# One decoder layer: three transposes of the middle block share the PSUM area of the quantisations, the feed-forward keeps its own PSUM banks, and six products per sequence run on VectorE

## What was changed

- The transposes of the keys, of the average and of the normed `x` go through `two` instead of `pair`, in the turns that the quantisations leave; `pair` is left to the feed-forward's output alone. ScalarE and VectorE read the four chunks of each from `two`.
- The output of the feed-forward of a sequence (`ffn_out`) is read from `pair` one period later than before.
- Six products of 128 x 1024 floats per sequence move from GpSimd to VectorE: the sum of the convolution's taps (two halves), `dt` times `b` (two halves), keys times values, and the average's quotient. In the convolution, VectorE adds the third tap to the first and the fourth to the second, and then the two sums.
- The order of the steps changes on all engines: the mixer's first products of sequence `b+1` (DT) start the period of `b` instead of ending the one before; `state` and the sums of the average (`wkv`, in two parts) lie between the two scales of the convolution.

The diff, cut to its core (the same moves in the prologues are left out):

```diff
-        pair_full = [sig(f"pair_full{i}", 4) for i in range(2)]
+        pair_full = [sig(f"pair_full{i}") for i in range(2)]
+        w_full = sig("w_full", 3)
...
-        hi_done, lo_done = sig("hi_done", 2), sig("lo_done", 2)
+        hi_done, lo_done = sig("hi_done"), sig("lo_done")
...
-            def conv(b, half):
-                c = slice(4 * half, 4 * half + 4)
-                wait(pool, tap0_done, b, 4 * half + 4)
-                wait(pool, tapm_done, b, 4 * half + 4)
-                g.tensor_tensor(xc[:, c], xc[:, c], z[:, c], ALU.add).then_inc(tap1_done.sem, 1)
-            def dt_b(b, half):
-                s = slice(4 * half, 4 * half + 4)
-                wait(pool, dt_done, b, half + 1)
-                wait(pool, bc_done, b, half + 1)
-                g.tensor_tensor(u[:, s], u[:, s], z[:, s], ALU.mult).then_inc(u_done.sem, 1)
...
-            def values(b):
-                wait(pool, ek_done, b)
-                wait(pool, v_in, b)
-                wait(pool, t2_done, b - 1)
-                g.tensor_tensor(ekv, ek, v, ALU.mult).then_inc(ekv_done.sem, 1)
-            def average(b):
-                wait(pool, rd_done, b)
-                wait(pool, num_done, b)
-                g.tensor_tensor(ekv, ekv, ek, ALU.mult).then_inc(q_done.sem, 1)
-                wait_apart(pool, pool_held, q_done, b)
-                g.tensor_copy(ekv[:, :, 0:1], v[:, :, 0:1]).then_inc(y0_done.sem, 1)
...
             def keys(b):
+                wait(act, w_full, b, 1)
+                wait(act, q_done, b - 1)
                 for m in range(KD):
-                    wait(act, pair_full[m // 2], b, 1)
-                    if m == 0:
-                        wait(act, q_done, b - 1)
-                    s.activation(ek[:, m], pair[m // 2][:, (m % 2) * T:(m % 2 + 1) * T], ACT.Exp,
+                    s.activation(ek[:, m], two[:, m * T:(m + 1) * T], ACT.Exp,
                                  bias=kb[:, m:m + 1]).then_inc(ek_done.sem, 1)
...
             def x2_high(b):
-                for i in range(2):
-                    wait(act, pair_full[i], b, 3)
-                    if i == 0:
-                        wait(act, hid_full, b - 1)
-                    s.activation(hi[:, 2 * i:2 * i + 2], pair[i][:].rearrange("p (c t) -> p c t", c=2), ACT.Copy,
-                                 scale=X_SCALE).then_inc(hi_done.sem, 1)
+                wait(act, w_full, b, 3)
+                wait(act, hid_full, b - 1)
+                s.activation(hi, two[:].rearrange("p (c t) -> p c t", c=KD), ACT.Copy, scale=X_SCALE).then_inc(hi_done.sem, 1)
             def gelu(b, q):
...
+                at(x_squares, b + 2)
                 at(softplus_exp, b + 1, 0)
-                at(x_squares, b + 2)
                 at(softplus_exp, b + 1, 1)
                 at(softplus_log, b + 1, 0)
                 at(softplus_log, b + 1, 1)
+                at(y_rounded, b, 0)
                 at(alpha, b + 1, 0)
+                at(x2_high, b - 1)
                 at(alpha, b + 1, 1)
-                at(y_rounded, b, 0)
-                at(x2_high, b - 1)
+                at(y_rounded, b, 1)
                 at(gelu, b - 1, 0)
-                at(y_rounded, b, 1)
+                at(y_channels, b, 0)
+                at(x_transposed, b + 2)
                 at(gelu, b - 1, 1)
-                at(y_channels, b, 0)
-                at(gelu, b - 1, 2)
                 at(y_channels, b, 1)
                 at(sum_abs, b + 1, 0)
-                at(x_transposed, b + 2)
+                at(gelu, b - 1, 2)
+                at(sum_abs, b + 1, 1)
+                at(tanh, b + 1)
                 at(gelu, b - 1, 3)
-                at(sum_abs, b + 1, 1)
                 at(conv_tap, b + 2, 0)
-                at(tanh, b + 1)
                 at(conv_tap, b + 2, 1)
                 at(gelu, b - 1, 4)
                 at(gelu, b - 1, 5)
                 at(gelu, b - 1, 6)
                 at(gelu, b - 1, 7)
+                at(keys, b)
+                at(conv_rounded, b + 2, 0)
                 at(silu, b + 1, 0)
                 at(silu, b + 1, 1)
-                at(keys, b)
-                at(conv_rounded, b + 2, 0)
                 at(conv_rounded, b + 2, 1)
                 at(conv_channels, b + 2, 0)
...
             def conv(b, half):
-                for k in range(2, TAPS):
-                    for j in range(4):
-                        m = 4 * half + j
-                        if k == 2:
-                            wait(dve, tap1_done, b, half + 1)
-                        else:
-                            wait(dve, taps_done, b, 8 * half + 4 * (k - 3) + j + 1)
-                        t.scalar_tensor_tensor(xc[:, m], xp[:, m, k:k + T], pcol("cw", TAPS * m + k), xc[:, m],
-                                               ALU.mult, ALU.add).then_inc(taps_done.sem, 1)
+                c = slice(4 * half, 4 * half + 4)
+                for m in range(4 * half, 4 * half + 4):
+                    wait(dve, tap0_done, b, m + 1)
+                    t.scalar_tensor_tensor(xc[:, m], xp[:, m, 2:2 + T], pcol("cw", TAPS * m + 2), xc[:, m],
+                                           ALU.mult, ALU.add).then_inc(taps_done.sem, 1)
+                for m in range(4 * half, 4 * half + 4):
+                    wait(dve, tapm_done, b, m + 1)
+                    t.scalar_tensor_tensor(z[:, m], xp[:, m, 3:3 + T], pcol("cw", TAPS * m + 3), z[:, m],
+                                           ALU.mult, ALU.add).then_inc(taps_done.sem, 1)
+                wait(dve, taps_done, b, 8 * half + 8)
+                t.tensor_tensor(xc[:, c], xc[:, c], z[:, c], ALU.add).then_inc(tap1_done.sem, 1)
             def conv_scales(b, i):
...
+            def dt_b(b, half):
+                s = slice(4 * half, 4 * half + 4)
+                wait(dve, dt_done, b, half + 1)
+                wait(dve, bc_done, b, half + 1)
+                t.tensor_tensor(u[:, s], u[:, s], z[:, s], ALU.mult).then_inc(u_done.sem, 1)
             def state(b, half):
                 s = slice(4 * half, 4 * half + 4)
...
                 t.tensor_tensor(cy[:, s], cy[:, s], u[:, s], ALU.mult).then_inc(yy_done.sem, 1)
+            def values(b):
+                wait(dve, ek_done, b)
+                wait(dve, v_in, b)
+                wait(dve, t2_done, b - 1)
+                t.tensor_tensor(ekv, ek, v, ALU.mult).then_inc(ekv_done.sem, 1)
+            def average(b):
+                wait(dve, rd_done, b)
+                wait(dve, num_done, b)
+                t.tensor_tensor(ekv, ekv, ek, ALU.mult).then_inc(q_done.sem, 1)
+                wait(dve, q_done, b)
+                t.tensor_copy(ekv[:, :, 0:1], v[:, :, 0:1]).then_inc(y0_done.sem, 1)
             def recurrence(b, half):
...
                     wait(dve, sb_done, b, m + 1)
                     t.scalar_tensor_tensor(ek[:, m], ek[:, m], eu[:, m:m + 1], sum_b[:, m, 0:T], ALU.mult, ALU.add)\
                         .then_inc(den_done.sem, 1)
+            def wkv_above(b):
                 for m in range(KD):
                     w = ew[:, m:m + 1].broadcast_to([P, T])
                     t.tensor_tensor_scan(sum_a[:, m, 1:T + 1], w, ekv[:, m], initial=0.0, op0=ALU.mult, op1=ALU.add)\
...
                 for i in range(TT):
-                    wait(dve, pair_full[i], b, 2)
                     if i == 0:
+                        wait(dve, w_full, b, 2)
                         wait(dve, x1_done, b)
-                    t.tensor_tensor(x1[:, i], x1[:, i], pair[i][:], ALU.add).then_inc(t2_done.sem, 1)
+                    t.tensor_tensor(x1[:, i], x1[:, i], two[:, i * D:(i + 1) * D], ALU.add).then_inc(t2_done.sem, 1)
                 statistics(b, x1, bn2, mv2, (t2_done, 0), st2_done, ag2_done)
             def mixed_norm(b):
...
             def x2_low(b):
-                for i in range(2):
-                    wait(dve, hi_done, b, i + 1)
-                    s = slice(2 * i, 2 * i + 2)
-                    t.scalar_tensor_tensor(lo[:, s], pair[i][:].rearrange("p (c t) -> p c t", c=2), X_SCALE, hi[:, s],
-                                           ALU.mult, ALU.subtract).then_inc(lo_done.sem, 1)
+                wait(dve, hi_done, b)
+                t.scalar_tensor_tensor(lo, two[:].rearrange("p (c t) -> p c t", c=KD), X_SCALE, hi, ALU.mult, ALU.subtract).then_inc(lo_done.sem, 1)
             def ffn_out(b):
                 for i in range(TT):
-                    wait(dve, pair_full[i], b, 4)
+                    wait(dve, pair_full[i], b)
                     if i == 0:
                         wait(dve, hl_done, b)
                     t.scalar_tensor_tensor(y[:, i], pair[i][:], a2_scale, b2_b[:], ALU.mult, ALU.add).then_inc(y_done.sem, 1)
...
+                wkv_above(0)
             def body(b):
+                at(x_maximum, b + 2)
+                at(product_out, b + 1, DT_OUT, 0)
+                at(product_out, b + 1, DT_OUT, 1)
+                at(average, b - 1)
+                at(product_out, b + 1, B_OUT, 0)
```

(150 more changed lines are left out.)

## The program it belongs to

```python
def forward(x, norm_w, input_proj_w, conv_w, conv_b, x_proj_w, dt_proj_w, A_log, out_proj_w):
    h = rmsnorm(x, norm_w)
    xp = bitlinear(h, input_proj_w)
    xc = depthwise_conv1d(xp, conv_w, conv_b, d_conv // 2)
    ...
    dt = jnp.clip(jax.nn.softplus(bitlinear(xc, dt_proj_w)), 0.001, 1.0)
    bc = bitlinear(xc, x_proj_w)
    b_t = jnp.clip(bc[..., :inner], -5.0, 5.0)
    c_t = jnp.clip(bc[..., inner:], -5.0, 5.0)
    alpha = jnp.exp(jnp.clip(dt * A, -10.0, 0.0))
    prefix = jnp.cumprod(alpha, axis=1)
    ...
    g = dt * b_t / prefix_shift
    hseq = prefix * jnp.cumsum(g, axis=1)
    y = hseq * jnp.tanh(c_t)
    y = jnp.nan_to_num(y, nan=0.0, posinf=0.0, neginf=0.0)
    y = jax.nn.silu(y)
    out = bitlinear(y, out_proj_w)
    return residual + out
...
x = _layernorm(x + _L0_attn_ref(x, L0_attn_norm_w, L0_attn_input_proj_w, L0_attn_conv_w, L0_attn_conv_b, L0_attn_x_proj_w, L0_attn_dt_proj_w, L0_attn_A_log, L0_attn_out_proj_w), axis=-1)
x = _layernorm(x + _L0_xattn_ref(8, 256, 512, L0_xattn_time_decay, L0_xattn_time_first, x, ctx_2048), axis=-1)
x = _layernorm(x + _L0_ffn_ref(x, L0_ffn_W1, L0_ffn_b1, L0_ffn_W2, L0_ffn_b2), axis=-1)
```

## The kernel as it stood

| | before |
|---|---|
| time, median of 3 (lowest to highest) | 1119.77 us (1118.74 to 1120.25) |
| the profiled execution: its time, its span | 1119.4 us, 1117.5 us |
| PE busy (matmul) | 644.3 us, 58% |
| VectorE (DVE) busy | 783.8 us, 70% |
| ScalarE (ACT) busy | 655.1 us, 59% |
| GpSimd (POOL) busy | 264.7 us, 24% |
| chain that ended last | DVE 34%, PE 27%, ACT 18%, issue 15%, POOL 3%, DMA 2% |

### One profiled run, no edit

The page is one execution under the profiler, slowest core; times in us unless marked ns, Lnnn a source line. Parts: engine busy times, 40 slices in busy tenths (PEclk is TensorE's granted clock), DMA queues, the critical chain, the costliest instruction groups (busy, mean ns, idle before and its releaser), DMA issues.

```text
span 1117.5 us, 12553 instructions
## 1 busy us (share of the span) xinstructions
PE 644.3 (58%) x4298; PEld 480.8 (43%) x4298; DVE 783.8 (70%) x1226; ACT 655.1 (59%) x925; POOL 264.7 (24%) x207
## 2 busy tenths in 40 slices
PE   0213442427427875886788478937875992773800
PEld 0112331315326744664675266526644851542500
DVE  0836699968877796879688877987796886124155
ACT  7767745374427573675568475737674772453533
POOL 1200001002023240424144232414141322131211
PEclk9955686557858995999699788969996995795955
DMA  9501512001001100200020002001000100113025
GB/s 361 223 0 46 199 58 94 1 0 57 1 0 37 40 3 18 77 1 20 1 76 1 19 1 75 0 19 57 0 19 0 58 1 19 57 50 138 20 101 199
DMA packets 18398, 59.88 MB, mean 54 GB/s; under 512 B 1712, under 2 KB 1712, under 8 KB 15280
## 3 DMA queue, kind: packets, MB, share of 16 engines
q1 hardware_dynamic: 18352, 59.29, 14.4%
HBM read 46.70 MB, written 12.58 MB: 53 GB/s over the span
## 4 chain that ended last, share of the span: by engine, by line
DVE 34%; PE 27%; ACT 18%; issue 15%; POOL 3%; DMA 2%; DVEq 0%; SPq 0%; ACTq 0%; POOLq 0%
PE big L1368 8%; PE hid L1509 6%; DVE work L1013 4%; PE pair L1519 3%; DVE work L1084 3%; ACT work L578 3%; DVE work L1061 3%; PE two L1419 2%; DVE work L1077 2%; PE two L1409 2%; DVE work L1041 2%; DVE work L942 2%; PE two L1457 2%; ACT work L647 2%; DVE sm L1021 1%
## 5 line engine op out<-in xcount | busy, mean ns | idle before, releaser
L1509 PE MATMUL hid<-work,w_late 128*128 128x256 f16 x1024 | 132.1, 286 | 18.1 <-DVE work L1170 12.0
L472 POOL TENSOR_TENSOR work<-work 128x512 f16<-128x512 f32 x64 | 88.5, 1383 | 223.4 <-ACT work L763 221.5
L1368 PE MATMUL big<-work,w_x 128*128 128x256 bf16 x1024 | 125.3, 284 | 4.3 <-DVE work L1041 4.3
L1519 PE MATMUL pair<-w_late,work 128*128 128x512 f16 x512 | 120.9, 381 | 8.4 <-POOL work L472 8.4
L1509 PEld LDWEIGHTS hid<-work,w_late 128*128 128x128 f16 x1024 | 104.0, 103 | 44.9 <-ACT work L753 8.9
L1368 PEld LDWEIGHTS big<-work,w_x 128*128 128x128 fp8e4 x1024 | 104.6, 102 | 20.5 <-issue 4.8
L1041 DVE TENSOR_TENSOR work<-big,work 128x512 f32<-128x512 f32 x96 | 64.4, 686 | 65.5 <-PE big L1368 65.0
L753 ACT ACTIVATE work<-hid,pk,sc 128x256 f32<-128x256 f32 x128 | 67.4, 557 | 60.0 <-PE hid L1509 60.0
L1368 PE MATMUL big<-work,w_dt 128*128 128x256 bf16 x512 | 74.2, 318 | 5.6 <-issue 5.6
L1013 DVE SCALAR_TENSOR_TENSOR work<-work,pk 128x256 f32<-128x256 f32 x128 | 72.4, 635 | 7.0 <-POOL work L459 7.0
L1519 PEld LDWEIGHTS pair<-w_late,work 128*128 128x128 f16 x512 | 49.6, 98 | 62.0 <-POOL work L472 13.9
(11 more groups left out here) (182 smaller groups left out, 1569.2 us busy)
## 6 DMA issues: line engine op xcount, KB each, us to landing
work<-x SPq DMA_DIRECT2D x16, 512.0 KB, 5.4
work<-w SPq DMA_DIRECT2D x8, 1024.0 KB, 4.7
work<-wx SPq DMA_DIRECT2D x7, 1024.0 KB, 23.9
w_late<-wdt SPq DMA_DIRECT2D x4, 1024.0 KB, 13.7
work<-ctxt SPq DMA_DIRECT2D x8, 512.0 KB, 4.0
x_dram<-work SPq DMA_DIRECT2D x8, 512.0 KB, 3.0
y_dram<-work SPq DMA_DIRECT2D x16, 256.0 KB, 2.0
work<-x_dram SPq DMA_DIRECT2D x8, 512.0 KB, 5.9
```

Source lines behind the costliest of these rows:

```text
L472: g.tensor_tensor(hl[:, o], h[:, o], hh[:, o], ALU.subtract).then_inc(hl_done.sem, 1)
L1368: last = t.matmul(big[use % NB][:, j], w[:, k, n0 + j * P:n0 + (j + 1) * P], rhs[:, k], start=(k == 0), stop=(k == kn - 1))
L1509: last = t.matmul(hid[i][:], w1v[:, k, m * P:(m + 1) * P], part_[:, k], start=(k == 0 and n == 0), stop=(k == KD - 1 and n == 1))
L1519: last = t.matmul(pair[i][:], part_[:, o, i * P:(i + 1) * P], w2v[:, m], start=(m == 0 and n == 0), stop=(m == KH - 1 and n == 1))
```

## A guess before measuring

VectorE was taken to bound the steady part; -7.5 + 7.4 - 6.5 = -6.6 us per period, over about six full periods -40 us, gave 1080 us, range 1040 to 1128, faster with chance 0.74.

## Measured

Run time went up by 0.74%.

| | before | after |
|---|---|---|
| time, median | 1119.77 us | 1128.51 us (1127.27 to 1132.29, 5 runs) |
| ratio to before, 95% interval | | 1.0074 (1.0061 to 1.0086) |
| profiled span | 1117.5 us | 1125.7 us |
| VectorE busy | 783.8 us | 789.3 us |
| GpSimd busy | 264.7 us | 141.0 us |

A forecast was written before the change was run, and what follows sets the result against it.

The forecast's parts named there:

- VectorE bounds the steady part: Steady periods: VectorE sets the 104.2 us period and waits in few places, the longest waits being 11.0 us together.
- Six products cost 7.4 us per period, and the quiet on GpSimd gives 6.5 back: VectorE, per period: six products at 1.23 us add 7.4 us; three instructions no longer stretched by GpSimd's traffic return 6.5 us.
- 7.5 of 11.0 us of waits are filled: VectorE's longest waits per period: work moved there or taken off the chain fills 7.5 of 11.0 us.
- The shared banks get longer chains, but there is other work under them: Two shared banks: chains grow by three transposes, but other work lies under them; no cost entered in the sum.
- strongest way to the other side: Shared banks become the bottleneck and the late second-half scale delays the next products: 3 us lost per period, 1138 us; slower 0.22.
- Start and end are left as they are: Outside about six full periods, at the kernel's start and end, the forecast counted no change.

## Review

### Why the prediction was wrong

Forecast was 1080 us, faster; the kernel took 1128.51 us against 1119.77, a ratio of 1.0074.

**The main cause.** In each period the convolution's last tap is followed by a chain: TensorE transposes the first half of the result, VectorE takes its scales, the same again for the second half, and then come the mixer's first products. The stretch from the last tap to VectorE's first instruction on those products grew from 20.0 to 31.9 us per period, by two waits. First, the convolution's transposes came 7.6 us after the last tap: TensorE stood in the last steps of the feed-forward and then had to leave the keys in the shared PSUM banks until ScalarE, also behind the feed-forward, had exponentiated them. Second, the scale of the second half was put behind the keys' product and the first sums of the average on VectorE, 9.1 us after that of the first half in place of 4.9. With both taken away by order alone (keys and convolution's transposes ahead of the feed-forward's last steps, second scale ahead of keys' product and sums), and no instruction removed, the kernel took 1062.71 us (0.9473 of before), the stretch 20.9 us and the period 95.8 us.

**"VectorE bounds the steady part": half right.** VectorE is the busiest engine, but over the four periods from 444.7 to 861.1 it was busy 337.3 of 416.4 us before, and 332.2 of 433.1 (446.2 to 879.3) after: less work in a longer time. What set the period was a closed chain of dependences through three engines; VectorE's order and load mattered only where they lay on it. With both waits taken away VectorE is busy 339.1 of 383.9 us.

**"Six products cost 7.4 us per period, and the quiet on GpSimd gives 6.5 back": the sum was about right.** The estimate was +0.9 us per period; over the kernel VectorE's busy time rose by 5.5 us, 0.7 per sequence, and in the four mid-kernel periods it even fell, by 1.3 us each. With the products alone put back on GpSimd the kernel got slower, 1143.28 us, though its mid-kernel periods stayed at 109.2 us. The Trainium skill (GPSIMD Engine Reference, Engine selection) says that GpSimd is about two times slower than VectorE on elementwise work of two inputs; the traces agree: 2.36 to 2.62 us there, 1.23 here.

**"7.5 of 11.0 us of waits are filled": this is the step that failed.** It put work into waits as if their ends stayed where they were. The 3.30 us wait between the two scales did vanish, but because VectorE came too late for it: the transposes were done at 751.2 and the scale began at 756.06. The 3.78 us ahead of the first product became 7.36, and the wait ahead of the first scale, which the forecast did not count, went from 1.30 to 6.40. The wait of VectorE's scans for the magnitudes from ScalarE, which nothing in the change filled, went from 3.94 to 5.54. Together these four went from 12.3 to 19.3 us per period. The room was really there: 10.9 us of VectorE's work lay in the 20.0 us before, and with what was moved there it is 17.9 us, still less than 20.0. It was the place, not the amount: work that goes into a wait must not stand ahead of the link that ends it.

**"The shared banks get longer chains, but there is other work under them": failed.** VectorE's other work between the last tap and the first scale, the first half of `state`, was 2.4 us long, against 8.8 us from the one to the other. The prediction named this very mechanism as its strongest way to the other side, with 3 us lost per period and 1138 us; measured were 3.9 us in one mid-kernel period (105.2 to 109.1 us) and 19.6 us over five.

**"Start and end are left as they are": failed in the other direction.** Where no convolution is left, from the first product of the last sequence to the last norm, the change won 10.6 us. Without this the kernel would have been 1.7% slower. What made it was not tried.

**The 8.0 us ahead of the last tap.** There the period became shorter, 85.2 to 77.2 us. That was not a gain by itself: VectorE was busy 8.0 us less there, mostly because the four products of `state`, 8.8 us before, moved behind the last tap. The last tap came earlier, but the feed-forward did not: before, TensorE was done with it 9.6 us ahead of the last tap, and after, the steps of it that stand ahead of the convolution's transposes ran until 3.0 us behind the tap. Only with the two waits gone did the time won ahead of the tap stay won: 74.9 us there, and 20.9 behind.

One thing is left open: the first two periods of the loop took 105.4 and 105.8 us after the change, the next three about 109. In the later ones ScalarE's gelu of the feed-forward starts some 2 us later in the period, and VectorE's wait for the magnitudes is 5.54 in place of 2.67 us. What starts it was not tried.

### What to carry to other kernels

When work is moved into an engine's wait, look at which link ends that wait and put the work behind the instruction that feeds it, not ahead. When a buffer gets another user, the question is not how long the new use takes (here 1.0 us of transposes) but whom its last reader queues behind (here ScalarE, after the feed-forward, 4.6 us from the transposes' start to the free banks). Judge a reorder by the closed chain of one period, link by link: busy times here said "a little less work", and the period was 3.9 us longer.

### What the runs showed of the hardware

VectorE's gap ahead of the scale of the convolution's first half comes back in all five periods of the kernel after (6.40 us in the one shown). The Trainium skill (Perfetto Trace Analysis, Optimization Strategy) says that such consistent bubbles can mean too little SBUF or PSUM for the next tile. The trace agrees in part: of the 7.6 us from the last tap to the transposes, 3.56 us are a wait for banks still being read. But the cure needed no more PSUM, only another order: with the keys put ahead of the feed-forward's last steps the first scale came 2.3 us after the last tap in place of 8.8.

Four scans on VectorE took 2.44 us, and 5.38 us when GpSimd's elementwise work ran beside them (1.52 and 2.72 us, from 635.52 to 639.73, the scans from 636.07). The Trainium skill (SBUF — State Buffer, Who interferes with whom) says that a VectorE instruction with two SBUF inputs contends with a GpSimd instruction that reads SBUF; the scans have two, and the trace agrees. Not expected was what followed. Putting the keys ahead of the feed-forward's last steps brought GpSimd's work beside these scans; as long as the second scale stood behind them, it came 12.7 us after the first in place of 9.1, which cost part of what the earlier keys won. The two changes of order (second scale ahead of the scans, keys earlier) gained 18.8 and 24.7 us alone and 65.8 us together, 22.3 more than the sum.

TensorE's granted clock, a mean over its two levels (1.2 and 2.4 GHz), was 0.87 of full speed over the four mid-kernel periods before, 0.86 after, and 0.93 with both waits taken away; its busy time there was 307.6, 317.7 and 298.3 us. So a part of that kernel's gain ahead of the last tap (77.2 to 74.9 us) may be the clock's. The stretch behind the last tap does not go by it. It took 20.0 us before at a granted clock of 0.51, nearly all at the lower level, after TensorE had been busy for 1.5 of the 9.6 us ahead of it. It took 31.9 us after at 0.75: the upper level up to 752, and the lower one (0.50) from 759 on, after TensorE had stood idle for 7.8 us in between. It took 20.9 us with both waits taken away, all at the upper level (1.00).
